# A four-layer graph network: target rows gathered in groups beside the normalization, the first edge stage only adds rows

### Which function is being tuned?

```python
edge_index = jnp.stack([src, dst])            # row = src, col = dst
h = jnp.maximum(_layernorm(x, axis=-1), 0.0)
# layer 0
loops = jnp.arange(n)
row = concatenate([edge_index[0], loops]); col = concatenate([edge_index[1], loops])
deg = segment_sum(ones, row, n);  dis = deg ** (-0.5)
agg = segment_sum(h[col] * (dis[row] * dis[col])[:, None], row, n)
x = x + h + relu(agg @ W.T + b)
...                                           # layers 1, 2 and 3
```

### What does the change do?

The target's rows are gathered while the normalization runs, in 49 groups of 8 tiles: GpSimd waits until the blocks that a group's targets lie in are written (`dst` is sorted), issues 8 indirect gathers from `t_src` and one store into a new table `t_row` in the order of the edges. The one-hot rows and matmuls that count the targets' degrees move into the normalization, five tiles per block. The edge stage loads its rows from `t_row` by plain transfers of SyncE, two tiles per pair. GpSimd only issues the adding scatters, and adds into `t_src`, which is now the only table: the normalization stores each row once. A pair's scatter waits for the pair two before; where a source of a pair occurs in the next pair too, its sum goes there by four more matmuls per pair (`cross`), and its own scatter is turned aside to spare rows. The clearing of `t_xs` moves from the setup to the edge stage; the setup clears `t_src` instead.

```diff
-        t_acc = dram("t_acc", (NR, D))
+        t_src = dram("t_src", (NS, D))
+        t_row = dram("t_row", (T * P, D))
...
+        def gather_ahead(gp):
+            def begin(r, u):
+                g0 = r * SLOTS + u
+                if needed(r):
+                    gp.wait_ge(P0["scat"][u].sem, P0["scat"][u].after(r * 16))
+                gp.tensor_copy(gq[:, u, :], keyg[:, bass.ds(g0 * GROUP, GROUP)]).then_inc(P0["index"].sem, 1)
+                stored_blocks = gp.value_load(blocks[0:1, bass.ds(g0, 1)], min_val=1, max_val=NB + 1)
+                gp.wait_ge(P0["written2"].sem, P0["written2"].after(stored_blocks))
+                gp.wait_ge(P0["index"].sem, P0["index"].after(g0 + 1))
+                for c in range(GROUP):
+                    gp.indirect_dma_start(gs2[u][:, c, :], None, t_src[0:N, :],
+                                          bass.IndirectOffsetOnAxis(ap=gq[:, u, c:c + 1], axis=0)) \
+                        .then_inc(P0["load"][u].sem, 16)
+            def store(r, u):
+                gp.wait_ge(P0["load"][u].sem, P0["load"][u].after((r + 1) * 16 * GROUP))
+                gp.dma_start(t_row[bass.ds((r * SLOTS + u) * GE, GE), :].rearrange("(p c) f -> p (c f)", c=GROUP),
+                             gs2[u].rearrange("p c f -> p (c f)")).then_inc(P0["scat"][u].sem, 16)
+            group_loop(gp, (begin, 0), (store, 1))
...
+        def sums_pool(gp):
             def body(p):
-                if table is not None:
-                    gath(p.plus(AHEAD))
                 gp.wait_ge(E0["sidx"].sem, E0["sidx"].after(p.q + 1))
                 gp.wait_ge(E0["tot"].sem, E0["tot"].after(p.q + 1))
-                if needed(p.q):
-                    gp.wait_ge(s["scat"].sem, s["scat"].after(p.q * 32))
+                if needed(p.q - 1):
+                    o = p.plus(-2)
+                    gp.wait_ge(R0["scat"][o.k].sem, R0["scat"][o.k].after(o.n * 32 + 32))
                 for c in range(2):
-                    gp.indirect_dma_start(target, ...
+                    gp.indirect_dma_start(t_src, bass.IndirectOffsetOnAxis(ap=sidx[:, p.k, c:c + 1], axis=0),
+                                          tot[:, p.k, c, :], None, compute_op=ALU.add).then_inc(R0["scat"][p.k].sem, 16)
...
+        def sums_vector(v, between):          # behind seq (is_equal) and cnt, per pair:
+                    v.wait_ge(E0["kt"].sem, E0["kt"].after(p.q + 2))
+                    if needed(p.q):
+                        v.wait_ge(E0["mm"].sem, E0["mm"].after(p.q))
+                    for c in range(2):
+                        i = nc.vector.scalar_tensor_tensor(out=cross[:, p.w, c, :], in0=turned_keys(p.plus(1)),
+                                                           scalar=src_f[:, bass.ds(p.q * 2 + c, 1)],
+                                                           in1=cnt[:, p.w, c:c + 1].to_broadcast([P, 2 * P]),
+                                                           op0=ALU.is_equal, op1=ALU.is_gt,
+                                                           accum_out=nxt[:, p.w, c:c + 1])
+                    i.then_inc(E0["cross"].sem, 1)
...
+        def sums_tensor(pe):                  # behind the four matmuls of seq and rows, per pair:
+                if not first:
+                    b = p.plus(-1)
+                    pe.wait_ge(E0["cross"].sem, E0["cross"].after(p.q))
+                    pe.wait_ge(E0["tot"].sem, E0["tot"].after(p.q))
+                    for d in range(2):
+                        o = EDGE[p.w] + d * 512
+                        for c in range(2):
+                            i = nc.tensor.matmul(ps[:, o:o + D], cross[:, b.w, c, d * P:(d + 1) * P], tot[:, b.k, c, :],
+                                                 start=False, stop=(c == 1))
...
-                sp.dma_start(rows_of(t_acc, b, p), oa[u][0:p]).then_inc(s["sto"][u].sem, 16)
...
-            node_loop(v, (body, 0))
+            node_loop(v, (body, 0), (target_hot, 0))
...
+            def load_target_rows(p):
+                if needed(p.q - RING + 1):
+                    sp.wait_ge(E0["mm"].sem, E0["mm"].after(p.q - RING + 1))
+                sp.dma_start(g[:, p.k, :, :], t_row.rearrange("(p t) f -> p t f", t=T)[:, bass.ds(p.q * 2, 2), :]) \
+                    .then_inc(T0["load"][p.k].sem, 16)
+            def clear_sums(p):
+                if p.u % 2 == 0:
+                    sp.dma_start(t_xs[bass.ds((p.r * UNROLL + p.u) * (CW // 2), CW), 0:XW1].rearrange("(p k) f -> p k f", k=8),
+                                 zrow).then_inc(S0["clear"].sem, 16)
```

More of the change, by code:

```diff
@@ L59 @@
 AHEAD = 3
-SCORE_AHEAD = 2
 TX = T + 2 * AHEAD
 NR = N + 2 * P
-EXTRA = {"ring": AHEAD, "kt": 1}
+NS = (N + 4 * P + 1 + 8 * P - 1) // (8 * P) * (8 * P)
+HOTS = 5
+assert HOTS * NB >= T - HOTS and HOTS * (NB + 1) >= T
 GROUP = 8
@@ L68 @@
 FULL = E // GE
+TAILP = (E - FULL * GE) // GROUP
+assert TAILP * GROUP == E - FULL * GE
 assert NGROUP * GE == T * P and NGROUP == FULL + 1
@@ L291, in gnn @@
         junk = sb("junk", [P, 2, 2 * P])
+        nxt = sb("nxt", [P, 2, 2])
         g = sb("g", [P, RING, 2, D])
@@ L328, in gnn @@
         BACK = (0, 3 * 512)
+        EDGE = (2 * 512, 6 * 512)
         SUMS = 2 * 512
@@ L332, in gnn @@
         NLD = 18
-        NDEG = 20
+        NDEG = 26
         HC = 2 * 512
@@ L366, in gnn @@
         zrow = dense[:, 13 * KD:13 * KD + 8 * XW1].rearrange("p (k f) -> p k f", k=8)
+        zflat = dense[:, 12 * KD:12 * KD + 8 * D]
+        CR = 13 * KD + 8 * XW1
+        cross = dense[:, CR:CR + 4 * 2 * P].rearrange("p (w c e) -> p w c e", w=2, c=2)
         W2 = 2 * XW1
@@ L395, in gnn @@
         normd = hpar[0]
+        aside = hpar[1]
         carried = sb("carried", [P, 2])
@@ L402, in gnn @@
         need = sb("need", [1, NB + 1], I32)
+        blocks = sb("blocks", [1, NGROUP], I32)
         gs3 = [dense[:, 9 * KD + i * GROUP * H2:9 * KD + (i + 1) * GROUP * H2].rearrange("p (c f) -> p c f", c=GROUP)
@@ L441, in gnn @@
         LN = "copy bn mv var std rs sc "
[L442 to L445, removed]
+        A0 = phase("node", NB + 1, LN + "nb h", {"ld": slots(16), "sto": slots(16)})
+        P0 = phase("late", 1, f"index:{NGROUP} written2:{NB + 1}",
+                   {"load": [16 * GROUP * len(range(u, NGROUP, SLOTS)) for u in range(SLOTS)],
+                    "scat": [16 * len(range(u, NGROUP, SLOTS)) for u in range(SLOTS)]})
+        H0 = phase("edge", NB + 1, "hot count")
+        E0 = phase("edge", NPAIR, "ring kt s cnt cross mdup:2 sidx mm tot")
+        T0 = phase("rows", NPAIR, "", {"load": [16 * len(range(k, NPAIR, RING)) for k in range(RING)]})
         C0 = phase("target_degrees", 1, "v close root made shared turned keys kept")
@@ L474, in gnn @@
         Z4 = phase("last_runs", 1, "made close total last:16")
-        def edge_pool(gp, s, table, target, t_out, rows=None):
-            def gath(p):
-                gp.wait_ge(s["ring"].sem, s["ring"].after(p.q + 1))
-                gp.sem_inc(tick, 1)
[L482 to L485, removed]
-            if table is not None:
-                for q in range(AHEAD):
-                    gath(Pair(0, q))
+        def gather_ahead(gp):
[3 more added lines that the diff above has]
+                    gp.wait_ge(P0["scat"][u].sem, P0["scat"][u].after(r * 16))
+                    gp.sem_inc(tick, 1)
+                gp.tensor_copy(gq[:, u, :], keyg[:, bass.ds(g0 * GROUP, GROUP)]).then_inc(P0["index"].sem, 1)
+                stored_blocks = gp.value_load(blocks[0:1, bass.ds(g0, 1)], min_val=1, max_val=NB + 1)
+                gp.wait_ge(P0["written2"].sem, P0["written2"].after(stored_blocks))
+                gp.sem_inc(tick, 1)
+                gp.wait_ge(P0["index"].sem, P0["index"].after(g0 + 1))
+                gp.sem_inc(tick, 1)
+                for c in range(GROUP):
[4 more added lines that the diff above has]
+                gp.wait_ge(P0["load"][u].sem, P0["load"][u].after((r + 1) * 16 * GROUP))
+                gp.sem_inc(tick, 1)
+                gp.dma_start(t_row[bass.ds((r * SLOTS + u) * GE, GE), :].rearrange("(p c) f -> p (c f)", c=GROUP),
+                             gs2[u].rearrange("p c f -> p (c f)")).then_inc(P0["scat"][u].sem, 16)
+            group_loop(gp, (begin, 0), (store, 1))
+            for u in range(SLOTS):
+                gp.wait_ge(P0["scat"][u].sem, P0["scat"][u].after(16 * len(range(u, NGROUP, SLOTS))))
@@ L490, in body @@
+        def sums_pool(gp):
             def body(p):
-                if table is not None:
-                    gath(p.plus(AHEAD))
-                gp.wait_ge(s["sidx"].sem, s["sidx"].after(p.q + 1))
+                gp.wait_ge(E0["sidx"].sem, E0["sidx"].after(p.q + 1))
                 gp.sem_inc(tick, 1)
-                gp.wait_ge(s["tot"].sem, s["tot"].after(p.q + 1))
+                gp.wait_ge(E0["tot"].sem, E0["tot"].after(p.q + 1))
                 gp.sem_inc(tick, 1)
-                if needed(p.q):
-                    gp.wait_ge(s["scat"].sem, s["scat"].after(p.q * 32))
```

(145 more changed lines are left out.)

58 lines of the change are left out of this document (27 added, 31 removed).

### What did one profiled run look like?

One profiled execution on the slowest core, in us unless ns is written; L12 is line 12 of the kernel. 1 busy time (PEld: TensorE's weight loads), 2 busy tenths in 40 slices (PEclk: granted clock), 3 DMA queues, 4 the chain that ended last, 5 costly groups with the idle time before them and its releaser, 6 DMA issues. The chain is left out here.

```text
span 7777.1 us, 107713 instructions
## 1 busy us (share of the span) xinstructions
PE 3451.5 (44%) x16871; PEld 2563.0 (33%) x16871; DVE 5027.6 (65%) x20181; ACT 2878.4 (37%) x6928; POOL 4996.3 (64%) x4625
## 2 busy tenths in 40 slices
PE   7201555555566788884000767700288333333000
PEld 1000333333456666664000555500266222222000
DVE  7767555555677888887776777622377255555654
ACT  0574000000577333333554666600133155555222
POOL 0002888888544677776665777277788677777577
PEclk9655656656788899997555888855699655555555
DMA  8897232333799333334666999822499333333343
GB/s 225 302 357 234 40 41 41 41 41 41 206 290 295 96 92 92 91 91 113 177 176 182 369 366 362 276 52 52 141 340 344 113 103 103 103 103 103 109 138 116
DMA packets 1124316, 1274.72 MB, mean 164 GB/s; under 512 B 220879, under 2 KB 933433, under 8 KB 1113734
## 3 DMA queue, kind: packets, MB, share of 16 engines
q1 hardware_dynamic: 924340, 976.28, 38.7%
q0 software_dynamic: 199904, 297.70, 16.4%
HBM read 680.81 MB, written 620.27 MB: 167 GB/s over the span
## 5 line engine op out<-in xcount | busy, mean ns | idle before, releaser
L655 POOL DMA_INDIRECT dense<-t_xs,ends x784 | 785.7, 1002 | 358.8 <-issue 183.1
L483 POOL DMA_INDIRECT g<-t_src,ends x398 | 401.6, 1009 | 772.0 <-DVE keyr L517 651.0
L1746 PE MATMUL ps<-dense,w 128*128 128x256 f32 x3136 | 730.3, 386 | 180.8 <-DVE dense L1457 150.2
L501 POOL DMA_INDIRECT t_acc<-tot,sidx x392 | 638.7, 1629 | 147.4 <-issue 130.0
L1746 PEld LDWEIGHTS ps<-dense,w 128*128 128x128 f32 x3136 | 580.9, 190 | 298.3 <-DVE dense L1457 188.3
L560 PE MATMUL ps<-ident,keyr 128*128 128x128 f32 x394 | 118.1, 398 | 1053.3 <-DVE seq L530 608.6
L741 ACT ACTIVATE estd<-emv,epsc 128x2 f32<-128x2 f32 (+1 forms) x588 | 174.1, 296 | 1027.9 <-DVE emv L724 1027.9
L1457 DVE SCALAR_TENSOR_TENSOR dense<-xT 128x256 f32<-128x256 f32 x1568 | 544.8, 420 | 2.8 <-ACT xT L1918 2.6
L655 POOL DMA_INDIRECT dense<-t_y,ends x392 | 373.1, 952 | 242.8 <-DVE ends L1550 155.4
L710 ACT ACTIVATE tot<-ps 128x256 f32<-128x256 f32 x196 | 75.1, 383 | 1224.0 <-PE ps L580 1224.0
L630 POOL DMA_INDIRECT t_yacc<-dense,gq x392 | 442.3, 1128 | 117.8 <-issue 112.8
(11 more groups left out here) (307 smaller groups left out, 12135.0 us busy)
## 6 DMA issues: line engine op xcount, KB each, us to landing
dense<-t_xs SPq DMA_DIRECT2D x78, 1320.0 KB
dense<-in_x SPq DMA_DIRECT2D x156, 640.0 KB
t_xs<-dense SPq DMA_DIRECT2D x98, 528.0 KB, 7.6
t_xs<-hb SPq DMA_DIRECT2D x78, 660.0 KB
t_sum<-dense SPq DMA_DIRECT2D x98, 512.0 KB
t_src<-dense SPq DMA_DIRECT2D x78, 640.0 KB
t_acc<-dense SPq DMA_DIRECT2D x78, 640.0 KB
dense<-t_acc SPq DMA_DIRECT2D x78, 640.0 KB
```

The lines of the kernel that those rows point to most:

```text
L483: gp.indirect_dma_start(rows[:, p.k, c, :], None, table, bass.IndirectOffsetOnAxis(ap=gidx[:, p.k, c:c + 1], axis=0)) \
L501: gp.indirect_dma_start(target, bass.IndirectOffsetOnAxis(ap=sidx[:, p.k, c:c + 1], axis=0), t_out[:, p.k, c, :], None, compute_op=ALU.add ...
L655: gp.indirect_dma_start(rows[:, p.k, c, :], None, table, bass.IndirectOffsetOnAxis(ap=gidx[:, p.k, c:c + 1], axis=0)) \
L1746: i = nc.tensor.matmul(ps[:, o:o + 2 * P], w1[:, k, :], xm[:, p.w, k, :], start=(k == 0), stop=(k == R - 1))
```

### What were the times without the change?

| | before |
|---|---|
| time, median of 3 runs | 7803.85 us (7795.47 to 7820.31) |
| the profiled execution's own time | 7778.81 us |
| its span in the profile | 7777.1 us |
| mean granted clock of TensorE | 0.691 |
| busy: PE, DVE, ACT, POOL | 44%, 65%, 37%, 64% |
| moved by DMA | 1274.72 MB, mean 164 GB/s |

### Did it help?

Run time went down by 4.0%.

The changed kernel takes 7494.7 us (median of 4 runs, 7476.58 to 7511.78) against 7803.41 us before (4 runs): a ratio of 0.9601, 95% interval 0.9573 to 0.9629, or 309 us less.

The account below looks back on a forecast made before the run. The prediction took GpSimd's issue to bound the first edge stage and to end the normalization last. Saving 421 us in the first and adding 215 us to the second gave -206 us, about 7595 us, range 7495 to 7710.

Parts of the forecast that it names:

- two terms of the sum: First edge stage: 421 us saved over 188 undisturbed pairs; setup and normalization stage: about 215 us added.
- 6.44 us per pair: First edge stage before: GpSimd issues two gathers of 1.009 us and two scatters of 1.601 us, each with 0.305 us gap.
- 3.8 us: First edge stage after: the two scatters staying on GpSimd take 2 x 1.907 us per pair.
- the pace of the new loop: First edge stage after: 4.2 us per pair, other engines close to GpSimd and sums chained through ScalarE, saving 421 us.
- the price that the prediction names for TensorE: First edge stage after: sixteen 0.404 us matmuls per pair instead of eight, less the degree counting.
- 13.1 us per group: Beside the normalization: GpSimd's eight gathers of 1.314 us, copy 0.53, store 0.59, load and waits 1.5; 49 groups 643 us.
- the stage grows by about 215 us: Normalization: gathers move beside it, GpSimd ends last at 643 us, against some 430 us for 78 blocks before.
- The 1.5 us for the register load and the waits: Beside the normalization: estimated GpSimd time per group on top of gathers, copy and store.
- about 6.5 us per block: Normalization: VectorE's time with five tiles of one-hot rows per block, 515 us in all, ending before GpSimd.
- The way to the other side: Beside the normalization: gathers under saturated DMA engines take twice as long, +740 us, kernel near 8120 us; slower overall had chance 0.10.

### Why was the prediction right or wrong?

The forecast was 7595 us, in a range from 7495 to 7710, 208 us less than before; measured were 7494.7 us, 309 us less and just under the range. The direction and the place held, and two terms of the sum were mis-sized, both on the dear side: too little saved in the edge stage, too much added to the normalization.

The main cause of the gain: the first edge stage went from 1308.7 us to 810.1 us, because GpSimd's issue fell from four indirect transfers per pair of tiles to two, and because neither the landing of the scatters nor VectorE took the freed time. Three parts of the change were needed together. With the two gathers put back into the loop and all else changed, the stage took 1308 us, as before. With the gathers gone and the old rule that a pair's scatters wait for those of the pair just before, it took 1232 us. With the gathers gone, the short wait, and VectorE's one-hot rows put back, it took 957 us. With all three parts of the change: 810.1 us.

- That GpSimd bounds the edge stage at 6.44 us per pair, and that its two scatters, which stay, need 3.8 us, held: scatters follow each other 0.30 us apart, 3.77 us per pair.
- The step that failed is the pace of the new loop. The prediction let the other engines set it at 4.2 us per pair, so that 188 pairs save 421 us; GpSimd set it at 3.77 us, and the stage gave 498.6 us. The 4.2 us follow from no row: the price that the prediction names for TensorE, sixteen passes of 0.404 us, would be 6.5 us, more than the whole pair of before. Those 0.404 us were the mean duration of a pass, and passes overlap: in the kernel before 1505 of them, 608 us by their durations, kept TensorE busy for 341.9 us. They were also taken at a granted clock of 0.61, a mean between the two levels of 1.2 and 2.4 GHz, over a stage in which TensorE was busy for 53% of the time. With the same sixteen passes and the gathers put back, at 6.43 us per pair, the clock read 0.67 and TensorE was busy 3.62 us per pair; in the changed kernel, at 3.77 us, it read 0.97 and TensorE was busy 2.31 us. The sums handed on through ScalarE kept GpSimd waiting for 5.8 us of 650 us. VectorE is what comes close: with one of the two scatters left out the pair still took 3.57 us, and VectorE waited for no other engine there.
- What the prediction did not say: taking the gathers out lays a new wait bare. In the kernel before, the two gathers stood between a pair's scatters and the next, and the landing was hidden behind them. Without them, and with the old wait, GpSimd idled 2.6 us per pair and a pair took 5.98 us. Handing the sums of shared sources on to the next pair is what allows a pair to wait for the one two before. The 3.8 us stood on it without naming it.
- That the gathers cost GpSimd 13.1 us per group beside the normalization, that it ends last, and that the stage grows by about 215 us, held but for the size. GpSimd does end last: the blocks are done at about 780 us, the last store at 860.7 us, and with half the gathers left out it ended at 794.3 us. A group took 11.8 us, 65 us less over the 49. The 1.5 us for the register load and the waits had no row under them and were too many; the trace shows 0.85 us between the copy and the first gather, 0.2 us instead of 0.53 us for the copy, and no gap ahead of the store. Against that, the first gather waited 25.6 us for the first block, a term that the sum left out. Setup and normalization grew by 170.5 us.
- That VectorE needs about 6.5 us per block with the one-hot rows, 515 us in all, held: the blocks ran from 257 to 780 us, 523 us. They are not what ends the stage: without the one-hot rows the blocks ended about 93 us earlier and the stage 21.7 us earlier. In that run the blocks took 422 us beside the gathers, as in the kernel before with its second store, so the dropped store did make room for the gathered rows.
- The way to the other side, gathers twice as long beside saturated DMA engines, did not come: a gather took 1.000 us with the DMA engines 81% busy, against 1.009 us in the edge stage of before.

The two misses point the same way, 78 us and 45 us, and the two terms make -498.6 + 170.5 = -328 us. The remaining stages, for which the sum had no term, read 48 us longer in the two profiled executions, which leaves the 280 us between their spans; the medians differ by 309 us. In six further executions, each of the changed kernel with one edit ahead of these stages, they took 31 to 53 us longer than in the one profiled execution of the kernel before. No run shows how much of that is real.

The Trainium skill, "DMA: Bandwidth & Descriptors", section "Rules for kernel authors", says that an accumulating transfer reads its destination and writes it later, so that another one's write to the same bytes in between is lost, and that one has to wait for the earlier semaphore. No run here shows such a loss.

### What carries over to other kernels?

Where one engine's issue time sets a loop, count what stands between a transfer and the wait for its landing: work taken off that engine can be what hid the wait, and then both have to go (1232 us with one, 810 us with both, of 1308.7). Price the other engines by their busy time, not by the mean duration of instructions that overlap, and expect it to move with the pace of the loop: the same TensorE work took 3.62 us per pair in a loop of 6.43 us and 2.31 us in one of 3.77 us, and VectorE, not TensorE, was next in line at 3.57 us. Work moved into a stage costs what it adds to the engine that ends that stage: GpSimd's gathers, together with them, cost 170 us there, of which VectorE's one-hot rows were about 22 us.

### What did the runs show of the hardware?

TensorE's granted clock went with the pace of the loop. With the same sixteen passes per pair in every run, it read 0.67 at 6.43 us per pair (gathers put back), 0.66 at 5.98 us (old wait), 0.79 at 4.5 us (one-hot rows put back), 0.97 at 3.77 us (the changed kernel) and 1.00 at 3.57 us (one scatter left out), each in the edge stage from 1000 us on.

The gathers beside the normalization took 1.000 us while VectorE wrote one-hot rows, and 0.950 us without them, though the DMA engines were then busier (91% against 81% while the blocks ran). So the load of the DMA engines is not what made them longer. In the changed kernel itself the 56 gathers that followed when the blocks were done, with VectorE idle, took 0.95 us. Here is the stretch of the kernel without one-hot rows, in the columns PE, PEld, DVE, ACT, POOL, clock, DMA share, GB/s:

```profile
258.00:700.00 442.00, 3.46 (x10) 1.35 (x10) 298.41 (x2139) 325.40 (x869) 309.04 (x368) 0.50 0.91 317
```

The Trainium skill, "SBUF — State Buffer", section "Who interferes with whom", says that VectorE in a two-port mode, which `tensor_scalar` can enter, and GpSimd exclude each other from a shared pair of ports. The 0.05 us per gather agree in direction, and are small; no run here isolates the port, and the counting matmuls were left out together with the rows.

An adding scatter kept its price when the loop around it changed: 1.601 us of issue before, 1.571 us after, a median of 3.3 us from issue to landing in both. The DMA engines went from 30% to 77% busy in the edge stage (the clearing of `t_xs` now runs there) without making the landing longer.
